# The last expert of a mixture-of-experts FFN is added by one-hot matmuls, and the loads at the end are put in another order

## What was changed

The first 15 experts are scattered as before. The last one isn't: VectorE scales it into bf16 (s_yb), and for every tile of 128 tokens TensorE sums in PSUM the accumulator tile (an fp32 matmul with the identity) and the last expert's rows (four bf16 matmuls with a one-hot matrix s_ohT, made in chunk 57 from a table of token numbers, s_itok, 1 MB). Statistics and normalization read that sum from PSUM. From chunk 56 on a chunk's loads are issued when the chunk before it has its w2. The x2 tiles are issued when chunk 63 has its w2, with other places for them and for all 16 accumulator tiles. VectorE adds x2 to the even tiles, GpSimd to the odd ones. The scatters of the other experts are issued one chunk earlier in GpSimd's order.

```diff
+    s_itok = sb("s_itok", [128, T], F32)
+    assert nc.sbuf_base <= base_mark + 10 * 1024
+    s_ohT = sb_at("s_ohT", s_oh_mark, [128, 2 * T], BF16)
+    s_yb = sb_at("s_yb", s_xg_mark, [128, 2 * 1024], BF16)
+    place = (0, 3, 4, 2, 1)
+    home = [TOP - SLOT * (place[k // 6] + 1) + 4096 * (k % 6) for k in range(30)]
+    x2f_home = home[0:6] + [s_ye_mark + 8192, s_ye_mark + 12288] + home[13:18:2] + home[19:24:2] + home[25:28:2]
+    acc_home = [s_ye_mark, s_ye_mark + 4096] + home[6:12] + home[12:18:2] + home[18:24:2] + home[24:28:2]
+    s_x2f = [sb_at(f"s_x2f{i}", x2f_home[i], [128, D], F32) for i in range(NT)]
+    s_acc = [sb_at(f"s_acc{i}", acc_home[i], [128, D], F32) for i in range(NT)]
...
+    pN = [nc.alloc_psum_tensor(f"pN{i}", [128, 1024], F32) for i in range(4)]
...
+    def second_there(eng, c):
+        uses = [k for k in range(c % RING, c + 1, RING) if (k in CAST) == (c in CAST)]
+        eng.wait_ge((w2b_in if c in CAST else w2_in)[c % RING], 16 * len(uses))
     def ffn_sync(y):
         for n, c in enumerate(CAST):
             y.wait_ge(y_t, c - RING + 1)
+            if c >= IN_ORDER and c - 1 not in CAST:
+                second_there(y, c - 1)
...
+    IN_ORDER = NCH - 8
...
-            if c % NDC == 2:
-                if c >= 10:
-                    scatter(g, (c - 10) // NDC)
-                if (c + 2) // NDC < E:
-                    gather(g, (c + 2) // NDC)
+            if c % NDC == 1 and c >= 9:
+                scatter(g, (c - 9) // NDC)
+            if c % NDC == 2 and (c + 2) // NDC < E:
+                gather(g, (c + 2) // NDC)
             if c not in CAST:
+                if c >= IN_ORDER and c - 1 in CAST:
+                    second_there(g, c - 1)
                 load_chunk(g, c)
         scatter(g, E - 2)
-        scatter(g, E - 1)
...
-        v.drain()
-        scale_out(v, E - 1)
+            if c == NCH - 7:
+                v.wait_ge(itok_in, 16)
+                for b in range(2):
+                    ins = v.tensor_scalar(s_ohT[:, b * T:(b + 1) * T], s_itok[:], s_idxf[:, 2 * E - 2 + b:2 * E - 1 + b],
+                                          None, ALU.is_equal)
+                ins.then_inc(ohT_v, 1)
+        v.wait_ge(y_t, NCH)
+        for st in range(2):
+            for dc in range(2):
+                ins = v.tensor_scalar(s_yb[:, st * 1024 + dc * 512: st * 1024 + (dc + 1) * 512],
+                                      pY[2 * st + dc][:], s_wcol[:, 2 * E - 2 + st:2 * E - 1 + st], None, ALU.mult)
+        ins.then_inc(ye_v, 1)
+    def load_x2f(y, a, b):
+        for i in range(a, b):
+            y.dma_start(s_x2f[i][:], sc_x2.ap()[i * 128:(i + 1) * 128, :]).then_inc(x2f_in[i // 2], 16)
+    def load_acc(y, a, b):
+        for i in range(a, b):
+            y.dma_start(s_acc[i][:], sc_acc.ap()[i * 128:(i + 1) * 128, :]).then_inc(acc_in[i // 2], 16)
     def last_sync(y):
+        second_there(y, NCH - 1)
+        y.wait_ge(y_t, 60)
+        load_x2f(y, 0, 6)
+        y.wait_ge(scat_out, 32 * (E - 2))
+        load_x2f(y, 6, 8)
+        y.wait_ge(scat_out, 32 * (E - 1))
+        load_acc(y, 0, 2)
+        y.wait_ge(y_t, 61)
+        load_acc(y, 2, 8)
+        for k in range(3):
+            y.wait_ge(y_t, 62 + k)
+            for i in range(8 + 3 * k, min(11 + 3 * k, NT)):
+                load_acc(y, i, i + 1)
+                load_x2f(y, i, i + 1)
         for i in range(NT):
-            y.wait_ge(y_t, 60 + i // 6)
-            y.dma_start(s_x2f[i][:], sc_x2.ap()[i * 128:(i + 1) * 128, :]).then_inc(x2f_in, 16)
-        y.wait_ge(y_t, NCH)
-        y.wait_ge(scat_out, 32 * E)
-        for i in range(12):
-            y.dma_start(s_acc[i][:], sc_acc.ap()[i * 128:(i + 1) * 128, :]).then_inc(acc_in[i], 16)
-        for i in range(NT):
-            if i < 4:
-                y.wait_ge(nf_s, i + 1)
-                y.wait_ge(out_v, i + 1)
-                y.dma_start(s_acc[i][:], sc_acc.ap()[(12 + i) * 128:(13 + i) * 128, :]).then_inc(acc_in[i], 16)
-            y.wait_ge(out_v, i + 1)
+            if i % 2:
+                y.wait_ge(out_g, i // 2 + 1)
+            else:
+                y.wait_ge(out_v, i // 2 + 1)
             y.dma_start(out_t.ap()[i * 128:(i + 1) * 128, :], s_x2f[i][:]).then_inc(out_out, 16)
         y.wait_ge(out_out, 16 * NT)
+    def last_tensor(t):
+        def others(i):
+            t.wait_ge(acc_in[i // 2], 32)
+            for dc in range(2):
+                t.matmul(pN[i % 4][:, dc * 512:(dc + 1) * 512], s_identf[:], s_acc[i][:, dc * 512:(dc + 1) * 512],
+                         start=True, stop=False)
+        def last(i):
+            for dc in range(2):
+                for b in range(2):
+                    ins = t.matmul(pN[i % 4][:, dc * 512:(dc + 1) * 512],
+                                   s_ohT[:, b * T + i * 128: b * T + (i + 1) * 128],
+                                   s_yb[:, b * 1024 + dc * 512: b * 1024 + (dc + 1) * 512],
+                                   start=False, stop=(b == 1))
+            ins.then_inc(sum_t, 1)
+        t.wait_ge(ohT_v, 1)
+        t.wait_ge(mul_v, 2 * NCH)
+        others(0)
+        others(1)
+        t.wait_ge(ye_v, E)
+        last(0)
+        last(1)
+        for i in range(2, NT):
+            if i >= 4:
+                t.wait_ge(nf_s, i - 3)
+            others(i)
+            last(i)
     def last_vector(v):
         for i in range(NT + 1):
             if i < NT:
-                v.wait_ge(acc_in[i % 12], 16 * (i // 12 + 1))
+                v.wait_ge(sum_t, i + 1)
                 if i >= 4:
                     v.wait_ge(nf_s, i - 3)
-                stats(v, s_acc[i % 12][:, 0:512], s_acc[i % 12][:, 512:1024], s_fs[i % 4], lnf_v)
-            if i == 0:
-                v.wait_ge(x2f_in, 16 * NT)
-            else:
+                stats(v, pN[i % 4][:, 0:512], pN[i % 4][:, 512:1024], s_fs[i % 4], lnf_v)
+            if i % 2:
+                v.wait_ge(x2f_in[i // 2], 32)
                 v.wait_ge(nf_s, i)
-                v.tensor_add(s_x2f[i - 1][:], s_x2f[i - 1][:], s_acc[(i - 1) % 12][:]).then_inc(out_v, 1)
+                v.tensor_add(s_x2f[i - 1][:], s_x2f[i - 1][:], s_acc[i - 1][:]).then_inc(out_v, 1)
+    def last_pool(g):
+        for i in range(1, NT, 2):
+            g.wait_ge(x2f_in[i // 2], 32)
+            g.wait_ge(nf_s, i + 1)
+            g.tensor_tensor(s_x2f[i][:], s_x2f[i][:], s_acc[i][:], ALU.add).then_inc(out_g, 1)
     def last_scalar(s):
         for i in range(NT):
             st = s_fs[i % 4]
             s.wait_ge(lnf_v, i + 1)
             rstd(s, st)
-            s.activation(s_acc[i % 12][:], s_acc[i % 12][:], AF.Identity,
+            s.activation(s_acc[i][:], pN[i % 4][:], AF.Identity,
                          bias=st[:, 6:7], scale=st[:, 5:6]).then_inc(nf_s, 1)
...
     def pool_program(g):
         attn_pool(g)
         ffn_pool(g)
+        last_pool(g)
...
         proj_sync(y)
+        y.wait_ge(list_v, 1)
+        y.dma_start(s_itok[:], iota_tok[:]).then_inc(itok_in, 16)
         ffn_sync(y)
         last_sync(y)
```

More of the change, by code:

```diff
@@ L44, in host_constants @@
         "c_sum16b": same.astype(bfdt),
+        "c_iota_tok": np.broadcast_to(np.arange(T, dtype=np.float32), (128, T)).copy(),
         "c_low16": (same & (part[:, None] < part[None, :])).astype(np.float32),
@@ L71, in build_program @@
     low16 = dram_in("c_low16", (128, 128))
+    iota_tok = dram_in("c_iota_tok", (128, T))
     listrow = dram_in("c_list", (128, 1280), BF16); steps = dram_in("c_steps", (128, GEO + 3 * ITERS))
@@ L84, in build_program, with sb_at @@
     sb = nc.alloc_sbuf_tensor
+    def sb_at(name, where, shape, dt):
+        nc.sbuf_base = where
+        return nc.alloc_sbuf_tensor(name, shape, dt)
     RING, SLOT, TOP = 5, 24576, 229344
@@ L191, in build_program @@
     s_wres = sb("s_wres", [128, 256], F32)
+    s_oh_mark = nc.sbuf_base
     s_oh = sb("s_oh", [128, NT * 256], BF16)
@@ L195, in build_program @@
     s_wcol = sb("s_wcol", [128, 2 * E], F32)
+    s_xg_mark = nc.sbuf_base
     s_xg = [sb(f"s_xg{i}", [128, 2 * 1024], BF16) for i in range(2)]
@@ L200, in build_program @@
     s_hb = [sb(f"s_hb{i}", [128, 1024], BF16) for i in range(2)]
+    s_ye_mark = nc.sbuf_base
     s_ye = [sb(f"s_ye{i}", [128, 2 * 1024], F32) for i in range(2)]
     assert nc.sbuf_base <= TOP - RING * SLOT
-    s_x2f, s_acc = [], []
-    for i in range(NT):
-        nc.sbuf_base = TOP - SLOT * ((0, 3, 4)[i // 6] + 1) + 4096 * (i % 6)
-        s_x2f.append(sb(f"s_x2f{i}", [128, D], F32))
-    for i in range(12):
-        nc.sbuf_base = TOP - SLOT * ((2, 1)[i // 6] + 1) + 4096 * (i % 6)
-        s_acc.append(sb(f"s_acc{i}", [128, D], F32))
+    nc.sbuf_base = base_mark
+    s_itok = sb("s_itok", [128, T], F32)
[8 more added lines that the diff above has]
+    s_acc = [sb_at(f"s_acc{i}", acc_home[i], [128, D], F32) for i in range(NT)]
     nc.psum_base = 0
@@ L235, in build_program @@
     pY = [nc.alloc_psum_tensor(f"pY{i}", [128, 512], F32) for i in range(4)]
+    nc.psum_base = 0
```

(25 more changed lines are left out.)

## What the kernel has to compute

```python
def _layernorm(x, axis=-1, eps=1e-5):
    m = jnp.mean(x, axis=axis, keepdims=True)
    v = jnp.var(x, axis=axis, keepdims=True)
    return (x - m) / jnp.sqrt(v + eps)
...
# attention: B = 8 batches (one per core), N = 2048 tokens, D = 1024, 8 heads, differential softmax
...
# FFN: E = 16 experts, DFF = 2048, CAPACITY = 256 tokens of each expert
router_logits = jax.nn.silu(hidden_states @ router_w1) @ router_w2
expert_probs = jax.nn.softmax(router_logits.transpose(0, 2, 1), axis=-1)
expert_weights, token_indices = jax.lax.top_k(expert_probs, cap)
expert_weights = expert_weights / (expert_weights.sum(-1, keepdims=True) + 1e-09)
expert_inputs = jax.vmap(lambda h, i: h[i])(hidden_states, token_indices)
gate = jax.nn.silu(jnp.einsum('becd,edf->becf', expert_inputs, w1))
value = jnp.einsum('becd,edf->becf', expert_inputs, w2)
expert_out = jnp.einsum('becf,efd->becd', gate * value, w3)
weighted = expert_out * expert_weights[..., None]

def combine(idx, vals):
    return jnp.zeros((s, d), vals.dtype).at[idx.reshape(-1)].add(vals.reshape(-1, d))
output = jax.vmap(combine)(token_indices, weighted)
...
x = x + _layernorm(attention(_layernorm(x)))
x = x + _layernorm(ffn(_layernorm(x)))
return x
```

## Where the time went without the edit

| what | value |
|---|---|
| time, median of 3 runs | 2580.75 us (2443.47 to 2627.81) |
| the profiled execution, its own time | 2442.69 us |
| its span, slowest core (core 4) | 2441.2 us |
| busy: PE, DVE, ACT, POOL | 82%, 39%, 34%, 9% |
| granted TensorE clock, mean of the cores | 0.916 to 0.924 |
| waits of PE for weights behind 2318 us | 2.06, 2.04, 1.40 us |
| last matmuls (pY, 16 of them) | 3.62 us from 2360.97 |
| an fp32 matmul with the identity, 128 columns (L1005) | 438 ns |
| in the last loop: the addition of x2, the normalization by ScalarE | 1.23 us, 1.24 us |

### Profiler output for the unedited kernel

One profiled execution on the slowest core, in us unless ns is written; L12 is line 12 of the kernel. 1 busy time (PEld: TensorE's weight loads), 2 busy tenths in 40 slices (PEclk: granted clock), 3 DMA queues, 4 the chain that ended last, 5 costly groups with the idle time before them and its releaser, 6 DMA issues.

```text
span 2441.2 us, 41450 instructions; the slowest of 8 cores (2422.8 to 2441.2 us)
## 1 busy us (share of the span) xinstructions
PE 2007.4 (82%) x15321; PEld 1440.2 (59%) x15321; DVE 948.9 (39%) x2398; ACT 834.3 (34%) x1107; POOL 211.9 (9%) x294
## 2 busy tenths in 40 slices
PE   5899999999999999988884189778687787786860
PEld 3577777777777777777442066555465464564540
DVE  5454544545454545433454723222131131221117
ACT  5455455554645555566454010000000000000005
POOL 0000000000000000010001101201111111111010
PEclk9999999999999999999997589989898898998985
DMA  9885767757585857599788969999999999999997
GB/s 247 157 119 95 116 94 112 108 105 104 105 110 99 112 97 113 88 147 113 176 212 163 146 137 226 250 224 225 231 228 219 246 219 222 240 227 222 234 265 278
DMA packets 65493, 416.78 MB, mean 171 GB/s; under 512 B 10162, under 2 KB 10708, under 8 KB 37460
## 3 DMA queue, kind: packets, MB, share of 16 engines
q0 software_dynamic: 30816, 243.55, 63.3%
q1 hardware_dynamic: 33120, 169.88, 21.4%
q10 hardware_dynamic: 1364, 0.70, 0.1%
HBM read 586.34 MB, written 153.09 MB: 303 GB/s over the span
## 4 chain that ended last, share of the span: by engine, by line
PE 63%; DMA 14%; another core or an unknown queue 7%; DVE 7%; issue 3%; ACT 3%; DVEq 2%; ACTq 1%; POOL 0%; SPq 0%; POOLq 0%
PE pA L692 19%; DMA s_w1c<-w 9%; PE pS L612 9%; PE pF L646 8%; PE pY L1293 6%; PE pG L1278 6%; PE pV L1278 5%; PE pF L659 4%; DMA s_w2c<-w 2%; DVEq L361 1%; DVE s_oh L1218 1%; PE pF L511 1%; PE pH L491 1%; DMA sc_acc<-s_ye,s_idx 1%
## 5 line engine op out<-in xcount | busy, mean ns | idle before, releaser
L798 ACT ACTIVATE s_et<-pS,s_bias 128x1024 bf16<-128x1024 f32 x512 | 570.2, 1114 | 463.9 <-PE pS L612 460.5
L692 PE MATMUL pA<-s_v,s_et 128*128 128x257 bf16 x4096 | 547.2, 274 | 18.4 <-DVE s_oc L717 8.0
L692 PEld LDWEIGHTS pA<-s_v,s_et 128*128 128x128 bf16 x4096 | 388.9, 98 | 134.1 <-issue 61.8
L1330 ACT ACTIVATE s_gs<-pG 128x512 bf16<-128x512 f32 x128 | 76.4, 597 | 863.4 <-PE pG L1278 863.4
L1278 PE MATMUL pG<-s_xgT,s_w1c 128*128 128x256 bf16 x2048 | 259.0, 290 | 130.9 <-DMA s_w1c<-w 129.2
L1278 PEld LDWEIGHTS pG<-s_xgT,s_w1c 128*128 128x128 bf16 x2048 | 211.5, 104 | 170.8 <-issue 135.2
L612 PE MATMUL pS<-s_qt,s_kt 128*128 128x256 bf16 x2048 | 307.2, 273 | 2.3 <-ACT s_et L798 2.0
L1293 PE MATMUL pY<-s_w3c,s_hb 128*128 128x512 bf16 x1024 | 255.5, 407 | 23.2 <-DMA s_w3c<-w 23.1
L1362 DVE TENSOR_TENSOR s_hb<-pV,s_gs 128x512 bf16<-128x512 f32 x128 | 88.4, 691 | 470.9 <-PE pV L1278 470.3
L1278 PE MATMUL pV<-s_xgT,s_w2c 128*128 128x256 bf16 x2048 | 238.8, 276 | 16.1 <-DMA s_w2c<-w 16.1
L1278 PEld LDWEIGHTS pV<-s_xgT,s_w2c 128*128 128x128 bf16 x2048 | 202.0, 99 | 57.7 <-issue 21.5
(11 more groups left out here) (228 smaller groups left out, 1560.5 us busy)
## 6 DMA issues: line engine op xcount, KB each, us to landing
sc_w<-w POOLq DMA_DIRECT2D x102, 1024.0 KB, 10.7
s_w1c<-sc_w SPq DMA_DIRECT2D x34, 1024.0 KB, 18.7
s_w2c<-sc_w SPq DMA_DIRECT2D x34, 1024.0 KB, 25.6
s_w3c<-sc_w SPq DMA_DIRECT2D x34, 1024.0 KB, 34.2
s_w1c<-w POOLq DMA_DIRECT2D x30, 1024.0 KB, 45.7
s_w2c<-w POOLq DMA_DIRECT2D x30, 1024.0 KB, 54.3
s_w3c<-w POOLq DMA_DIRECT2D x30, 1024.0 KB, 63.2
s_xstage<-x SPq DMA_DIRECT2D x16, 512.0 KB, 9.1
```

The costliest lines, as they stand in the source:

```text
L692: ins = t.matmul(pA[qt][:, 0:257], s_et[q % 4][:, i * 256 + qt * 128: i * 256 + qt * 128 + 128], s_v[h % 2][:, kt * 257:(kt + 1) * 257], s ...
L798: s.activation(s_et[q % 4][:], pS[q % 2][:], AF.Exp, bias=s_bias[:, h % 2:h % 2 + 1], scale=SCALING).then_inc(exp_s, 1)
L1330: s.activation(s_gs[c % 2][:, k * 512:(k + 1) * 512], pG[k][:], AF.Silu).then_inc(silu_s, 1)
```

## Expected

Transfers bound the FFN, then a serial chain, then VectorE. After the change, 25 MB from about 2340 at 370 GB/s take 68 us (2408), plus 3 us for last addition and landing and 3 us for the table: 2414 us, range 2400 to 2434.

## Measured

Change in run time: -0.31%.

The changed kernel takes 2438.03 us (median of 9 runs, 2436.01 to 2506.61) against 2447.22 us before (9 runs): ratio 0.9969, interval 0.9954 to 0.9984. By that ratio it is 7.6 us less, where 28 were forecast. The highest times on both sides come from runs in which the granted clock of one die was lower; the ratio leaves them out.

What follows compares the result with a forecast made beforehand.

Steps and rivals of the forecast that it cites:

- The weights in order, with x2 behind them, bring the last matmul forward by 6 us: End of the FFN: waits of 2.06, 2.04 and 1.40 us and a slow stretch go, last matmul ends near 2358.
- The 23 us behind the last matmul shrink to 4: Between last matmul and first statistics: 23 us without arithmetic become one multiplication and TensorE's first sum, 19 us off the path.
- The sum by transfers, 68 us from 2340 plus 3 us: Tail: 25 MB of x2, accumulator and output at 370 GB/s until 2408, then 3 us for last addition and landing.
- TensorE at the high clock needs 2.6 us a tile, VectorE 2.3: Last loop: TensorE's matmuls take 2.6 us a tile; with additions shared with GpSimd, VectorE takes 2.3, 37 us in all.
- The rival of a TensorE that stays at 1.2 GHz: Last loop: TensorE waits for every accumulator tile and stays slow, 5.2 us a tile, 83 us from 2358, time 2447 us.
- forecast price of 3 us: Early in the transfer-bound FFN: loading the extra 1 MB table of token numbers costs about 3 us.

## Afterwards

### Why the prediction was wrong

The forecast was 2414 us, 28 less; measured were 7.6 us less (ratio 0.9969, interval 0.9954 to 0.9984). The direction was right, the size was not.

**The main cause: up to the first accumulator tile of the last loop the DMA engines are the bound, and the change leaves their work as it was.** The bytes are 416.78 MB before and 416.79 after, since one scatter of 1 MB was traded for a table of 1 MB; the engines' idle time behind 2240 us is 15.6 us before and 16.7 after. Variants of the changed kernel that only reordered transfers stayed between 0.996 and 0.998 of before: the accumulator tiles ahead of x2 0.9965, a softer rule for the order of the weights 0.9967, the old order of the FFN's transfers 0.9962, no rule 0.9983. What took transfers out shortened it: without the 8.4 MB of x2 0.9932 (0.9910 to 0.9954), without two of the scatters (2.1 MB that are added in memory) 0.9924 (0.9900 to 0.9949). The whole miss lies ahead of the first statistics: the last matmul ended at 2368.3 and not near 2358, and from there to the first statistics passed 14.7 us and not 4. The remaining way to the end took 53.4 us, and the forecast time leaves 52 for it.

**"The weights in order, with x2 behind them, bring the last matmul forward by 6 us": this step failed.** The last down projection starts at 2364.64 instead of 2360.97. The step took TensorE's waits for weights as a fault of order, while they show how much is queued, and it put at nothing that two scatters are now issued ahead of the last weights: before, GpSimd had waited for them until 2355.18 and 2369.60. With these two left out, the last down projection of the slower cores starts at 2348.2 to 2350.1 instead of 2361.1 to 2364.6, some 13 us sooner, although the rule of order stays. With the old order of scatters and weights, and x2 still behind the weights, it starts at 2357.0 to 2364.4, where the kernel before has 2357.7 to 2362.4: x2 behind the weights is worth about 1 us. The rule alone, put into the old kernel, gave 1.0011 (0.9998 to 1.0024). Each queue's order counts as well: with the rule taken out, the scatter of expert 13 kept GpSimd 37.56 us and with it the loads of chunk 61 behind it, and TensorE waited 13.43 us for them. One reading was off too: the waits of 2.06, 2.04 and 1.40 us are for the three matrices of chunk 61, which GpSimd loads, and none is for chunk 62.

**"The 23 us behind the last matmul shrink to 4": right in mechanism, wrong in size.** The scatter and its landing left the chain, and the 23.1 us became 14.7. The rest is a wait of 7.38 us for the first accumulator tile, issued behind eight x2 tiles at 2355.94, and the low clock that TensorE then starts at (6.32 us for eight fp32 records against 3.60 where there was no wait). Order alone does not win it: with the accumulator tiles first it went, and 4.1 us came back in the loop and 3.3 us behind it. Without the loads of x2 it went for good, and the way from the last down projection to the end fell from 71.7 to 60.7 us.

**The sum by transfers, 68 us from 2340 plus 3 us: two terms wrong, and in the loop transfers were not the limit.** The start: x2 was issued at 2355.94, 16 us later, since the weights were later. The time: from there to the start of the last addition at 2427.9 passed 72.0 us, in which the engines moved 343 GB/s and not 370. That is not the most they can do, as the loop ran at TensorE's pace: behind its first tile TensorE waited once, for 0.25 us, and first to last statistics took 40.7 us with x2 and 40.4 without, while the share of the DMA engines fell from 1.01 to 0.59. The end: 8.4 us from the start of the last addition, not 3. GpSimd adds in 2.34 us what VectorE added in 1.23, SyncE waits 2.3 us for the store as before, and then 3.2 us at the end of the program, which the profile puts down to TensorE's sequencer; before, that was 0.4. The Trainium skill, GPSIMD Engine Reference, section 4.1 Engine selection, puts such an addition of two operands at about half VectorE's speed; 2.34 against 1.23 us agrees.

**"TensorE at the high clock needs 2.6 us a tile, VectorE 2.3": held.** The timeline has 1.72 us of fp32 and 0.86 us of bf16 matmuls a tile, and from the first tile's statistics to the last's, 15 steps, it took 40.7 us, 2.71 a tile; VectorE was busy 17.46 of 20 us in that loop, 2.3 a tile. The rival of a TensorE that stays at 1.2 GHz did not come true: the granted clock is 0.98 to 1.00 in the loop, after one slow start.

**What stays open.** No run took out the new table alone, so its forecast price of 3 us is not shown; none gave all additions to VectorE, where the durations promise about 1 us at the end. What the idle stretches of the DMA engines cost is open: with the accumulator tiles first they summed to 8.2 to 8.7 us on the later cores, against 13.9 to 16.7 with the full change, and the time was the same, but on another chip. Why the program's end waits 3.2 us for TensorE is not known. How much the engines' work for a scatter exceeds its bytes wasn't isolated: two of them moved the FFN's end by 13 us, where 2.1 MB at the 227 GB/s that the changed kernel moved from 2280 to 2360 would be 9, by that arithmetic alone.

### What to carry to other kernels

Where an engine waits for transfers again and again up to the end of a stage, count first what the change adds to their work and takes from it: an order that ends one wait can start another, and here only transfers taken out shortened the time. A DMA share near 1 does not say that the transfers bind what runs beside them: the last loop took as long at 1.01 as at 0.59, and TensorE without a wait was the sign. Before moving a blocking instruction (here an indirect DMA with a wait) ahead of loads in one engine's program, look at what it waits for, and at what is queued ahead of that. A late consumer's wait at the start of a loop is worth removing only if the loop behind it has slack in its transfers.

### What the runs showed of the hardware

Two scatters of 1 MB each that add into memory, left out, gave back 13 us at the FFN's end; an estimate from their bytes and the 227 GB/s of that stretch is 9 us. In the kernel before, the last scatter landed 11.05 us after its second half was issued.

Loads on two queues slow each other. In the changed kernel without the rule, w1 of chunk 61 was issued at 2314.38 and TensorE could start on it at 2362.10, while the loads of the chunks 62 and 63 and a scatter were in flight; under the rule it was issued at 2311.86 and used at 2322.32. The Trainium skill, DMA: Bandwidth & Descriptors, section Queues, rings and completion order, says that each engine takes turns between the queues that have work; these two times agree with that.

The cores end in pairs: 2436.3 and 2418.5, 2435.0 and 2414.1, 2433.8 and 2413.4, 2433.9 and 2416.4 us for cores 0 and 1, 2 and 3, 4 and 5, 6 and 7, and in every trace that has this tail one core of each pair is ahead by 10 us or more. Which one it is changes from run to run. The time is that of the later one, so reading one core alone misleads by 20 us.
